# First layer norm by token rows and a transposing DMA in place of TensorE transposes, in an AdaLN block of linear attention and a gated MLP

## The chip, the cores and the metric

The kernel runs on one core of a Trainium2 chip. The metric is the device time of one execution in microseconds (us), the median of three runs. A profiled execution gives the trace; its span runs from the first to the last instruction of the core.

## The reference

x has 4 batches of 2048 tokens of 512 features. c (4 x 512) gives six modulation vectors of each batch. All data are f32; the kernel multiplies matrices as sums of products of f16 halves (a high half, and a low half that holds the rest).

```
mod = (silu(c) @ wmod).reshape(4, 6, 1, -1);  sa, ca, ga, sb, cb, gb = mod[:, 0..5]
ga, gb = sign(.) * max(|.|, 0.25)
h = layernorm(x) * (1 + ca) + sa
r, k, v = sigmoid(h @ Wr.T), h @ Wk.T, h @ Wv.T
scale[t] = sigmoid(decay) ** t
state = cumsum(k * v / clip(scale, 1e-10), over t) * scale
out = r * state, normalised over tokens and features of the batch, * gn_weight + gn_bias
x = x + ga * (out @ Wo.T)
h = layernorm(x) * (1 + cb) + sb
x = x + gb * (fwht(silu(h @ W1.T) * (h @ W3.T)) @ W2.T)
```

## The kernel before, in words

The work has two phases. The first (`phase1`, once in each engine's program) goes over 16 tiles of 512 tokens, numbered 0 to 15 here, four a batch (`t` counts them). Batch 0 is written out with `prep == "max"`, batches 1 and 2 are a hardware loop with `prep == "w13"`, batch 3 has `prep == "w2"`; a fifth pass (`prep == "none"`) finishes batch 3. Every engine runs its own list in order and waits on semaphores, so the order in the code is the order on the engine. The second phase (the MLP) starts at about 800 us and is all TensorE work.

In a tile TensorE makes v, k and r for each of four groups of 128 output features (`c` = 0 to 3), 12 matmuls of 512 columns each, so 36 a group. Operand `h1t` holds the normed and modulated tile, features on partitions, high and low half; there are two such buffers, used in turn. In batches 1 to 3 the output product of the tile of one batch earlier follows (48 matmuls, `L1732` to `L1734`).

How `h1t` is made for the next tile, before:
- VectorE takes the statistics of `xa` (the next tile, tokens on partitions), GpSimd the power -0.5 (`L571`), and VectorE subtracts the mean and multiplies by the spread (`normalise`, `L1082`), at the end of a tile.
- After group `c` = 1 of the following tile TensorE transposes `xa` in 16 pieces of 128 x 128, f32 (`transposes`, `L1574`), into banks 0 to 3. SyncE, which issues every DMA, waits for that (`t1_ready`) and loads the next x into `xa` (`L429`).
- ScalarE reads each bank twice with scale and bias per feature (`modulate1`, `L761` to `h_tmp`, `L763` to the high half). VectorE subtracts for the low half (`low_half`, `L1086`).

VectorE also does, for every group, the product of k and v (`L1349`), its weighting (`L1354`) and the scan over tokens (`L1362`), and frees the banks by it: the third product of a group waits for `kv_done` of the group before. In batch 0 it takes besides the maxima of 12 blocks of weights (`L1389`), four in each of tiles 0, 1 and 2; SyncE loads the blocks into two staging buffers by turns (`load_block`). In batch 3 TensorE mixes W2 (`mixing_slice`, `L1612`), for which SyncE loads a slice (`L425`).

Of the kernel before, what the change touches and what calls it, by code (L numbers as in the profile page):

```python
# [21 lines left out]
ALU = mybir.AluOpType  # L22
# [39 lines left out]
def adaln_block_kernel(nc, x, w_att, w13, w2t, c_t, w_mod, columns, identity, hadamard, mixing, out):  # L62
    with ExitStack() as ctx:
# [23 lines left out]
        h1t = [place(24 + 8 * i, [P, KC, 2 * T], F16) for i in range(2)]  # L87
# [5 lines left out]
        h_tmp = place(76, [P, KC, T])  # L93
        stage_a = place(86, [P, 2048])
# [30 lines left out]
        row_tmp = place(174, [P, 4, D])  # L125
# [6 lines left out]
        had_half = place(84.5, [P, P], F16)  # L132

# [90 lines left out]

        gates_dram = nc.dram_tensor("gates_scratch", [1, NB * D], F32).ap()
# [47 lines left out]
        h1_done = sem("h1_done")  # L273
        v_ready = sem("v_ready")
# [82 lines left out]
        def _(sp):  # L357
# [36 lines left out]

            def load_block(i):
# [12 lines left out]
            def phase1(b, wo, prep, last=False):  # L408
                for t in range(TPB):
                    n = b * TPB + t  # L410
                    if prep == "max" and t < TPB - 1:
                        load_block(KC * t)
                        load_block(KC * t + 1)
# [12 lines left out]
                    if prep != "none" and not (last and t >= TPB - 2):  # L426

                        sp.wait_ge(t1_ready, KC * (n + 2))
                        sp.dma_start(xa, x_tiles[n + 2]).then_inc(xa_in, 16)  # L429
                    if last and t >= TPB - 2:  # L430

                        if t == TPB - 2:
                            sp.wait_ge(t1_ready, KC * NT)
                        else:
                            sp.wait_ge(h1_done, KC * NT)
# [4 lines left out]
                    if prep == "max":  # L440
                        if t < TPB - 1:
                            load_block(KC * t + 2)
                            load_block(KC * t + 3)
# [112 lines left out]
        def _(pool):  # L556
# [90 lines left out]
            def phase1(b, qkv, wo, prep, last=False):  # L647
                for t in range(TPB):
                    n = b * TPB + t
                    if qkv:  # L650
# [3 lines left out]
                        if prep == "max" and t == TPB - 1:  # L654
                            pool.wait_ge(block_peak, 3 * KC + 2)
                            nc.gpsimd.partition_all_reduce(later_peak, later_own, P, RMAX).then_inc(later_all, 1)
                        if wo and t == 0:
                            batch_coefficients(b - 1)
                        for c in range(KC):
# [11 lines left out]
                            if prep == "max" and t == 0 and c == 1:  # L671
                                pool.wait_ge(peaks_done, 2)
                                nc.gpsimd.partition_all_reduce(peak_o, peaks_o, P, RMAX).then_inc(peak_all, 1)
                            if last and t == TPB - 1 and c == 1:
                                power2(1)
# [73 lines left out]
        def _(act):  # L749
# [3 lines left out]
            def modulate1(n, h_next, norm, b, chunks=range(KC)):  # L753

                for c in chunks:
                    act.wait_ge(t1_ready, KC * n + c + 1)

                    if not (isinstance(n, int) and n == 0):
# [4 lines left out]
                    nc.scalar.activation(h_next[:, c, 0:T], ps[c][:, :], ACT.Identity, scale=coef(ln_a, norm, b, c),  # L763
                                         bias=coef(ln_b, norm, b, c)).then_inc(h1_read, 1)

# [110 lines left out]
            def phase1(b, qkv, wo, prep, last=False):  # L876
                for t in range(TPB):
# [26 lines left out]
                    for c in range(KC):  # L904
# [3 lines left out]
                        if not (isinstance(g, int) and g < 2):  # L908
                            act.wait_ge(state_done, g - 1)
                        copy(kv_buf[:, c % 2, :], ps[bank_rkv(c, 0)][:, :],  # L910
                             un_v[:, KC * t + c:KC * t + c + 1]).then_inc(v_read, 1)
# [4 lines left out]
                        nc.scalar.activation(r_buf[:, c, :], ps[bank_rkv(c, 2)][:, :], ACT.Sigmoid, scale=un_qkv  # L916
# [3 lines left out]
                        if c == 1 and not (last and t == TPB - 1):  # L920
                            modulate1(n + 1, h1t[(t + 1) % 2], 0, b + (t + 1) // TPB)
# [137 lines left out]
        def _(dve):  # L1059
# [24 lines left out]

            def low_half(dst, src):
                return nc.vector.tensor_tensor(dst[:, T:2 * T], src, dst[:, 0:T], ALU.subtract)  # L1086
# [28 lines left out]
            def decay_factors():  # L1115
# [9 lines left out]
                nc.vector.tensor_scalar(un_v, fac, un_qkv, None, ALU.mult).then_inc(scales_done, 1)  # L1125
# [57 lines left out]
            for c in range(KC):  # L1183
# [4 lines left out]
                low_half(h1t[0][:, c, :], h_tmp[:, c, :]).then_inc(h1_done, 1)  # L1188
# [137 lines left out]
            def phase1(b, qkv, wo, prep, last=False):  # L1326
                for t in range(TPB):
                    n = b * TPB + t
                    if prep == "max" and t == TPB - 1:
                        block_maxima()  # L1330
# [12 lines left out]
                    if qkv:  # L1343
                        for c in range(KC):
# [3 lines left out]
                            dve.wait_ge(v_read, g + 1)  # L1348
# [612 lines left out]
```

## Time and profile before

| | |
|---|---|
| median of 3 runs | 2547.29 us (2547.02 to 2547.7) |
| the profiled execution | 2547.54 us |
| its span | 2545.7 us |
| TensorE busy | 2517.3 us, 99% |
| VectorE, ScalarE, GpSimd busy | 71%, 44%, 38% |
| granted TensorE clock | 0.999 of full speed |

The profiled execution took 1.84 us more than its span, and 0.25 us more than the median.

### The profile page before, as it was taken

To read this page: it belongs to the slowest core of one execution; us is meant where nothing else is said; L and a number is where in the kernel's file an instruction comes from. 1 tells how busy PE (TensorE), PEld (TensorE's weight loads), DVE (VectorE), ACT (ScalarE), POOL (GpSimd) and SP (SyncE) were. 2 spreads that over 40 slices of the span, in tenths; PEclk is the share of its full clock that TensorE was granted. 3 is DMA by queue.
4 is the path that set the end of the run, shared out by engine and by line. 5 is a ranking of instruction groups with operands and counts; after the bars stand their busy time and mean duration, and the time that the engine had idled before them with its cause. 6 is when DMAs were issued, how large, how long until landed. Compare 5 with 4: busy or idle time off the path is not lost.

```text
span 2545.7 us, 37405 instructions
## 1 busy us (share of the span) xinstructions
PE 2517.3 (99%) x14480; PEld 1425.6 (56%) x14480; DVE 1807.1 (71%) x2232; ACT 1119.2 (44%) x1618; POOL 961.1 (38%) x692
## 2 busy tenths in 40 slices
PE   7999999999999999999999999999999999999999
PEld 2444444444444746557475665747566574756656
DVE  8988878877776676767567675856767685676655
ACT  3235545445464354435435443443544444353433
POOL 0113435335555334226233423523342352344323
PEclk9999999999999999999999999999999999999999
DMA  7333342535447325323522532352253235324322
GB/s 276 124 133 112 112 174 95 190 128 171 152 163 283 103 102 200 112 89 111 190 101 102 200 112 92 108 200 97 103 193 116 88 108 203 102 102 155 119 84 73
DMA packets 104549, 348.68 MB, mean 137 GB/s; under 512 B 7348, under 2 KB 23092, under 8 KB 96824
## 3 DMA queue, kind: packets, MB, share of 16 engines
q1 hardware_dynamic: 104376, 346.29, 38.6%
q8 instruction: 118, 1.93, 0.3%
q14 instruction: 55, 0.45, 0.1%
HBM read 286.47 MB, written 59.79 MB: 136 GB/s over the span
## 4 chain that ended last, share of the span: by engine, by line
PE 90%; POOL 2%; DMA 1%; issue 1%; ACT 0%; DVE 0%; POOLq 0%; SPq 0%; ACTq 0%; DVEq 0%
PE bank L1773 15%; PE bank L1775 15%; PE bank L1777 15%; PE bank L1852 8%; PE bank L1851 8%; PE bank L1849 8%; PE bank L1566 5%; PE bank L1568 5%; PE bank L1567 5%; PE bank L1574 2%; PE bank L1732 1%; PE bank L1734 1%; PE bank L1733 1%; POOL arena L691 1%; PE bank L1612 1%
## 5 line engine op out<-in xcount | busy, mean ns | idle before, releaser
L1773 PE MATMUL bank<-arena 128*128 128x512 f16 x1792 | 679.2, 379 | 0.1
L1775 PE MATMUL bank<-arena 128*128 128x512 f16 x1792 | 679.2, 379 | 0.0
L1777 PE MATMUL bank<-arena 128*128 128x512 f16 x1792 | 679.2, 379 | 0.0
L751 ACT ACTIVATE arena<-bank 128x512 f32<-128x512 f32 (+1 forms) x502 | 297.2, 597 | 863.4 <-PE bank L1777 697.7
L1852 PE MATMUL bank<-arena 128*128 128x256 f16 x1792 | 488.5, 273 | 0.0
L1849 PE MATMUL bank<-arena 128*128 128x256 f16 x1792 | 488.5, 273 | 0.0
L1851 PE MATMUL bank<-arena 128*128 128x256 f16 x1792 | 488.4, 273 | 0.0
L751 ACT ACTIVATE arena<-arena 128x512 f16<-128x512 f32 (+4 forms) x392 | 356.5, 950 | 118.3 <-DVE arena L1509 39.6
L717 POOL TENSOR_TENSOR arena<-arena 128x512 f32<-128x512 f32 x64 | 95.2, 1487 | 607.8 <-DVE arena L1469 409.1
L1566 PE MATMUL bank<-arena 128*128 128x512 f16 x768 | 291.8, 380 | 5.0 <-DVE arena L1086 4.9
L1777 PEld LDWEIGHTS bank<-arena 128*128 128x128 f16 x1792 | 175.4, 98 | 211.3
L1568 PE MATMUL bank<-arena 128*128 128x512 f16 x768 | 291.8, 380 | 1.2 <-issue 1.2
L1567 PE MATMUL bank<-arena 128*128 128x512 f16 x768 | 291.7, 380 | 0.0
L1773 PEld LDWEIGHTS bank<-arena 128*128 128x128 f16 x1792 | 175.3, 98 | 204.1 <-ACT arena L751 0.6
L1775 PEld LDWEIGHTS bank<-arena 128*128 128x128 f16 x1792 | 175.4, 98 | 203.1
L744 POOL TENSOR_TENSOR arena<-arena 128x512 f32<-128x512 f32 x128 | 161.0, 1269 | 133.6 <-DVE arena L1524 133.6
L669 POOL TENSOR_TENSOR arena<-arena 128x512 f32<-128x512 f32 x64 | 87.6, 1375 | 290.4 <-DVE arena L1362 110.7
L1503 DVE TENSOR_TENSOR arena<-arena,bank 128x512 f32<-128x512 f32 x128 | 88.0, 687 | 151.8 <-PE bank L1777 151.8
L1851 PEld LDWEIGHTS bank<-arena 128*128 128x128 f16 x1792 | 175.3, 98 | 25.3
L1849 PEld LDWEIGHTS bank<-arena 128*128 128x128 f16 x1792 | 175.3, 98 | 25.1
L1852 PEld LDWEIGHTS bank<-arena 128*128 128x128 f16 x1792 | 175.3, 98 | 20.5
L720 POOL TENSOR_TENSOR arena<-arena 128x512 f32<-128x512 f32 x64 | 87.5, 1368 | 252.7 <-DVE arena L1516 252.7
(155 smaller groups left out, 3630.5 us busy)
## 6 DMA issues: line engine op xcount, KB each, us to landing
arena<-w_scratch SPq DMA_DIRECT2D x128, 896.0 KB, 4.6
arena<-w_scratch SPq DMA_DIRECT2D x112, 512.0 KB, 3.4
arena<-x SPq DMA_DIRECT2D x32, 1024.0 KB, 5.7
arena<-x_scratch SPq DMA_DIRECT2D x30, 1024.0 KB, 7.5
x_scratch<-arena SPq DMA_DIRECT2D x16, 1024.0 KB, 3.9
w_scratch<-arena SPq DMA_DIRECT2D x8, 1792.0 KB, 8.7
arena<-w SPq DMA_DIRECT2D x8, 1024.0 KB, 6.6
arena<-w2t SPq DMA_DIRECT2D x8, 1024.0 KB, 8.0
```

Of the source, the lines that this page charges most:

```text
L717: nc.gpsimd.tensor_tensor(s3, x, y, ALU.subtract).then_inc(s_done, 1)
L744: nc.gpsimd.tensor_tensor(channels(x1[u], tp, h), channels(x1[u], tp, h), two_chunks(act1[tp]), ALU.add).then_inc(y_done, 1)
L751: return nc.scalar.activation(dst, src, ACT.Copy, scale=scale)
L1566: nc.tensor.matmul(psum, a_hi, b_hi, start=(i == 0), stop=False)
L1567: nc.tensor.matmul(psum, a_hi, b_lo, start=False, stop=False)
L1568: last = nc.tensor.matmul(psum, a_lo, b_hi, start=False, stop=(i == len(pairs) - 1))
L1773: nc.tensor.matmul(psum[:, :], buf[:, kk, 2 * w, :], hop[:, h, 2 * kk, :], start=(first and kk == 0), stop=False, skip_group_check=True)
L1775: nc.tensor.matmul(psum[:, :], buf[:, kk, 2 * w, :], hop[:, h, 2 * kk + 1, :], start=False, stop=False, skip_group_check=True)
L1777: end = nc.tensor.matmul(psum[:, :], buf[:, kk, 2 * w + 1, :], hop[:, h, 2 * kk, :], start=False, stop=(last and kk == 1), skip_group_chec ...
L1849: nc.tensor.matmul(out_half, hi, w[:, :, q, 0, :], start=(first and q == 0 and tc == 0), stop=False, skip_group_check=True)
L1851: nc.tensor.matmul(out_half, hi, w[:, :, q, 1, :], start=False, stop=False, skip_group_check=True)
L1852: end = nc.tensor.matmul(out_half, lo, w[:, :, q, 0, :], start=False, stop=(last and q == PAIRS - 1), skip_group_check=True)
```

## The change

Tiles 0 and 1 keep the old way (with another layout of `h1t`). From tile 2 on:

- The scale `(1 + ca) * s` is no column any more but a row: VectorE makes it for the four batches in tile 0, SyncE writes the rows to DRAM, reads one back and spreads it over the partitions (`a_row`), and again at `t` = 2 for the next batch. `modulate_rows` subtracts the mean and multiplies by that row, in place of `normalise`.
- ScalarE makes the high half of each of four blocks of token rows (`high_rows`), VectorE the low half (`low_rows`), both in `h_rows`, tokens on partitions, f16.
- One transposing DMA of SyncE, 1 MB, turns `h_rows` into `h1t`. The x of the next tile is loaded ahead of it, once the low rows are done (`h1_done`), not once the transposes are (`t1_ready`). TensorE waits for `h1_in` at the tile's start.
- The shift `sa` leaves the operand. Its products with the three weights are made once by 96 small matmuls at the end of tile 0 (`shift_products`), scaled by VectorE in tile 1 (`shifts`), and added as bias where ScalarE and VectorE read v, r and k, from tile 2 on.
- The 12 block maxima are spread over tiles 0 to 3 (`BLOCK_TURNS`), and what follows them goes to `c` = 1 and `c` = 3 of tile 3.

```diff
             def load_block(i):
...
-                    if prep == "max" and t < TPB - 1:
-                        load_block(KC * t)
-                        load_block(KC * t + 1)
+                    if prep == "max":
+                        for i in {0: (0, 1), 1: (4, 5, 6), 2: (7, 8, 9), 3: (10, 11)}[t]:
+                            load_block(i)
...
-                    if prep != "none" and not (last and t >= TPB - 2):
-
-                        sp.wait_ge(t1_ready, KC * (n + 2))
-                        sp.dma_start(xa, x_tiles[n + 2]).then_inc(xa_in, 16)
+                    elif prep != "none" and not (last and t == TPB - 1):
+
+                        sp.wait_ge(h1_done, KC * (n + 2))
+                        if not (last and t >= TPB - 2):
+                            sp.dma_start(xa, x_tiles[n + 2]).then_inc(xa_in, 16)
+                        else:
+                            sp.sem_inc(passed, 1)
+                        sp.wait_ge(r_ready, KC * n)
+                        sp.sem_inc(passed, 1)
+                        sp.dma_start_transpose(h1t[(t + 1) % 2].rearrange("p l i (k t) -> p (l i k) t", t=P),
+                                               h_rows.rearrange("p l i d -> p (l i d)")).then_inc(h1_in, 16)
...
+            def high_rows(n):
...
+                for i in range(TC):
+                    act.wait_ge(ln_done, TC * n + i + 1)
+                    act.sem_inc(passed, 1)
+                    copy(h_rows[:, 0, i, :], xa[:, i, :], rstd[:, i:i + 1]).then_inc(h1_read, 1)
...
+            BLOCK_TURNS = ((0, 0), (0, 1), (0, 2), (0, 3), (1, 1), (1, 2), (1, 3), (2, 0), (2, 2), (2, 3), (3, 0), (3, 1))
+
+            def modulate_rows(tile, b):
+
+                dve.wait_ge(rows_in, 16 * (b + 1))
+                dve.sem_inc(passed, 1)
+                for i in range(TC):
+                    nc.vector.scalar_tensor_tensor(out=tile[:, i, :], in0=tile[:, i, :], scalar=mv[:, 2 * i:2 * i + 1],
+                                                   in1=a_row, op0=ALU.subtract, op1=ALU.mult).then_inc(ln_done, 1)
+
+            def low_rows(n):
+
+                for i in range(TC):
+                    dve.wait_ge(h1_read, KC * n + i + 1)
+                    dve.sem_inc(passed, 1)
+                    nc.vector.scalar_tensor_tensor(out=h_rows[:, 1, i, :], in0=xa[:, i, :], scalar=rstd[:, i:i + 1],
+                                                   in1=h_rows[:, 0, i, :], op0=ALU.mult, op1=ALU.subtract
+                                                   ).then_inc(h1_done, 1)
...
+                for i in range(3 * KC):
+                    dst = ps[0][:, 256 + 2 * NB * i:256 + 2 * NB * (i + 1)]
+                    o, c = divmod(i, KC)
+                    for k in range(KC):
+                        w = w_rkv[:, KC * o + k, P * c:P * (c + 1)]
+                        w_lo = w_rkv[:, KC * o + k, D + P * c:D + P * (c + 1)]
+                        nc.tensor.matmul(dst.rearrange("p (l b) -> p l b", l=2), w, shift_cols[:, k], start=(k == 0), stop=False)
+                        last = nc.tensor.matmul(dst[:, 0:NB], w_lo, shift_cols[:, k, 0, :], start=False, stop=(k == KC - 1))
...
-                            if c == 1 and not (final and t == TPB - 1):
-
-                                pe.wait_ge(ln_done, TC * (n + 2))
...
+                            if c == 1 and prep == "max" and t == 0:
+
+                                pe.wait_ge(ln_done, TC * 2)
+                                pe.wait_ge(h1_read, KC)
                                 for i in range(KC):
...
                                     transposes(i, xa, i).then_inc(t1_ready, 1)
```

The order of SyncE's queue in tiles 0 to 3, before (`w` and `w2t` are the blocks of weights, `x` at `L429` is the load of `xa`):

```order
13 L403 DMA arena<-w 128x2048 x2
14 L429 DMA arena<-x 128x4x512
15 L403 DMA arena<-w 128x2048 x4
16 L429 DMA arena<-x 128x4x512
17 L403 DMA arena<-w 128x2048 x2
18 L405 DMA arena<-w2t 128x4x512 x2
19 L429 DMA arena<-x 128x4x512
20 L405 DMA arena<-w2t 128x4x512 x2
```

And now, over the same stretch:

```order
13 L436 DMA arena<-w 128x2048 x2
14 L461 DMA arena<-x 128x4x512
15 L424 DMA rows_scratch<-arena 4x512
16 L418 DMA arena<-rows_scratch 128x512
17 L436 DMA arena<-w 128x2048 x5
18 L467 DMA arena<-x 128x4x512
19 L472 DMA_TRANSPOSE arena<-arena 128x32x128
20 L436 DMA arena<-w 128x2048
21 L438 DMA arena<-w2t 128x4x512 x2
22 L467 DMA arena<-x 128x4x512
23 L472 DMA_TRANSPOSE arena<-arena 128x32x128
24 L418 DMA arena<-rows_scratch 128x512
```

In tile 1 three blocks (the last three of row 17) go out before the x load; the transposing DMA stands behind the x load each time.

VectorE in tile 1, from the normalising of tile 2's x to the low half, before:

```order
84 L1082 TENSOR_SCALAR arena<-arena 128x512 x4
85 L1349 SCALAR_TENSOR_TENSOR arena<-bank,arena 128x512
86 L1354 SCALAR_TENSOR_TENSOR arena<-arena 128x512
87 L1362 SCALAR_TENSOR_TENSOR arena<-arena 128x512
...
95 L1242 SCALAR_TENSOR_TENSOR arena<-arena 4x2x512
96 L1389 TENSOR_REDUCE arena<-arena 128x1
97 L1349 SCALAR_TENSOR_TENSOR arena<-bank,arena 128x512
...
101 L1389 TENSOR_REDUCE arena<-arena 128x1
102 L1086 TENSOR_TENSOR arena<-arena 128x512 x4
```

And now (`L1166` is `modulate_rows`, `L1188` to `L1192` are `shifts`, `L1174` is `low_rows`):

```order
87 L1166 SCALAR_TENSOR_TENSOR arena<-arena 128x512 x4
88 L1464 SCALAR_TENSOR_TENSOR arena<-bank,arena 128x512
...
98 L1357 SCALAR_TENSOR_TENSOR arena<-arena 4x2x512
99 L1188 COPY arena<-bank 128x96
100 L1189 TENSOR_TENSOR arena<-arena 128x48
101 L1190 TENSOR_SCALAR arena<-arena 128x16
102 L1192 TENSOR_SCALAR arena<-arena 128x4 x16
103 L1464 SCALAR_TENSOR_TENSOR arena<-bank,arena 128x512
...
107 L1506 TENSOR_REDUCE arena<-arena 128x1
108 L1174 SCALAR_TENSOR_TENSOR arena<-arena 128x512 x4
```

One block maximum (row 96 before) is gone from the stretch, and 19 small instructions of `shifts` have come in its place.

## Rows read from the trace of the kernel before

**Rows 1.** The page: busy us of each engine, share of the span, instructions.

```profile
PE 2517.3 (99%) x14480; PEld 1425.6 (56%) x14480; DVE 1807.1 (71%) x2232; ACT 1119.2 (44%) x1618; POOL 961.1 (38%) x692
```

**Rows 2.** Waits of TensorE: line, releaser, us in total, times, longest.

```profile
PE bank L1582 <- DMA arena<-w_mod: 11.3, 2, 10.2
PE bank L1566 <- DVE arena L1086: 4.9, 1, 4.9
PE bank L1732 <- DVE arena L1086: 3.0, 3, 1.4
PE bank L1612 <- DMA arena<-w2t: 1.1, 1, 1.1
```

**Rows 3.** Timeline of TensorE in tile 1: start us, us, instruction.

```profile
77.61 0.39 PE L1566 MATMUL bank<-arena 128*128 128x512 f16 x1
...
85.49 0.65 PE L1592 MATMUL bank<-arena 4*128 4x4 f32 x8
...
93.85 1.91 PE L1574 MATMUL bank<-arena 128*128 128x128 f32 x16
95.60 0.38 PE L1566 MATMUL bank<-arena 128*128 128x512 f16 x1
95.82 0.38 PE L1567 MATMUL bank<-arena 128*128 128x512 f16 x1
```

**Rows 4.** The chain that ended last: transposes of tiles 5 and 6.

```profile
236.34 1.75 PE bank L1574 x16
279.53 1.75 PE bank L1574 x16
```

**Rows 5.** The chain that ended last: from tile 11's end to tile 12's mixing.

```profile
532.78 3.87 DMA x_scratch<-arena
538.05 13.22 DMA arena<-w2t
551.41 3.67 PE bank L1612 x8
```

**Rows 6.** Timeline of TensorE's weight loads at 85.5 us.

```profile
85.48 0.57 PEld L1592 LDWEIGHTS bank<-arena 4*128 4x128 f32 x8 [0.42 <-issue]
```

**Rows 7.** Timeline of VectorE in tile 1.

```profile
83.71 1.91 DVE L1082 TENSOR_SCALAR arena<-arena 128x512 f32<-128x512 f32 x4 [0.58 <-POOL arena L571]
85.54 0.74 DVE L1349 SCALAR_TENSOR_TENSOR arena<-bank,arena 128x512 f32<-128x512 f32 x1
...
88.42 0.15 DVE L1139 TENSOR_SCALAR arena<-bank 128x16 f32<-128x16 f32 x1
...
93.59 2.27 DVE L1389 TENSOR_REDUCE arena<-arena 128x1 f32<-128x2048 f32 x1
95.78 0.73 DVE L1349 SCALAR_TENSOR_TENSOR arena<-bank,arena 128x512 f32<-128x512 f32 x1
...
101.43 2.49 DVE L1086 TENSOR_TENSOR arena<-arena 128x512 f16<-128x512 f32 x4
```

**Rows 8.** Groups by line and form, 84 to 112 us: count, busy us, mean ns.

```profile
L1354 DVE SCALAR_TENSOR_TENSOR arena<-arena 128x512 f32<-128x512 f32 x3 | 2.3, 751 | 0.5 <-DVE arena L1349 0.3
```

**Rows 9.** Groups by line and form, whole span, ScalarE.

```profile
L751 ACT ACTIVATE arena<-arena 128x512 f16<-128x512 f32 x196 | 116.6, 619 | 48.2 <-DVE arena L1509 39.6 <-DVE arena L1516 8.5
L761 ACT ACTIVATE arena<-bank,arena 128x512 f32<-128x512 f32 x64 | 50.6, 790 | 7.0 <-DVE arena L1147 6.8
```

**Rows 10.** DMA issues, whole span: count, size, median us from issue to landing.

```profile
arena<-x SPq DMA_DIRECT2D x32, 1024.0 KB, 5.7
arena<-w_att SPq DMA_DIRECT2D x4, 1024.0 KB, 12.8
arena<-w_mid SPq DMA_DIRECT2D x4, 0.5 KB, 6.2
arena<-columns SPq DMA_DIRECT2D x1, 6.0 KB, 1.6
```

**Rows 11.** DMA in 4 to 12 us, a stretch with loads queued.

```profile
DMA packets 1605, 3.04 MB, mean 380 GB/s; under 512 B 53, under 2 KB 141, under 8 KB 1605
```

**Rows 12.** DMA issues in 236 to 244 us (tile 5).

```profile
arena<-x SPq DMA_DIRECT2D x1, 1024.0 KB, 9.3
```

More of the change, by code:

```diff
@@ L86, in adaln_block_kernel @@
         w_rkv = place(0, [P, 3 * KC, 2 * D], F16)
-        h1t = [place(24 + 8 * i, [P, KC, 2 * T], F16) for i in range(2)]
+        h1t = [place(24 + 8 * i, [P, 2, TC, KC * P], F16) for i in range(2)]
         xa = place(40, [P, TC, D])
@@ L93, in adaln_block_kernel @@
         h_tmp = place(76, [P, KC, T])
+        h_rows = place(76, [P, 2, TC, D], F16)
+        a_row = place(174, [P, D])
         stage_a = place(86, [P, 2048])
@@ L223, in row_blocks, with by_chunk, token_blocks @@
             return tile.rearrange("p (q two d) -> p two q d", two=2, d=P)[:, h]
+        def by_chunk(tile, half, k):
+            return tile[:, half, :, P * k:P * (k + 1)]
+        def token_blocks(tile):
+            return tile.rearrange("p (i t) -> p i t", t=P)
+        rows_dram = nc.dram_tensor("rows_scratch", [NB, D], F32).ap()
         gates_dram = nc.dram_tensor("gates_scratch", [1, NB * D], F32).ap()
@@ L919, in phase1 @@
                             split_w2(t - 1)
-                        if c == 1 and not (last and t == TPB - 1):
-                            modulate1(n + 1, h1t[(t + 1) % 2], 0, b + (t + 1) // TPB)
+                        if c == 1 and prep == "max" and t == 0:
+                            modulate1(1, h1t[1], 0, 0)
+                        elif c == 1 and not (last and t == TPB - 1):
+                            high_rows(n + 1)
                         if c == 1 and prep == "w2" and t > 0:
@@ L1658, in phase1 @@
                                     pe.wait_ge(mod_copied, 4)
-                                product(ps[bank_rkv(c, o)][:, :],
+                                product(token_blocks(ps[bank_rkv(c, o)][:, :]),
                                         [(w_rkv[:, KC * matrix + k, P * c:P * (c + 1)],
                                           w_rkv[:, KC * matrix + k, D + P * c:D + P * (c + 1)],
-                                          h[:, k, 0:T], h[:, k, T:2 * T]) for k in range(KC)]).then_inc(ready, 1)
+                                          by_chunk(h, 0, k), by_chunk(h, 1, k)) for k in range(KC)]).then_inc(ready, 1)
                             if c == 0 and prep == "w2" and t > 0:
@@ L1704, in phase1 @@
                             mod_rows_of((CB, GB))
+                            shift_products()
                     if prep == "none" and t == TPB - 1:
```

161 lines of the change are left out of this document (114 added, 47 removed).

## Prediction

> **What bounds the kernel now.** I read the page's busy times first: TensorE is busy 2517.3 of 2545.7 us [rows 1], so the idle time is 28.4 us in all. The waits of TensorE show where it is: 11.3 us for the first modulation weights, 4.9 us ahead of tile 0, and then almost nothing, 3.0 us in three places and 1.1 us for W2's first slice [rows 2]. So every microsecond taken from TensorE's list counts in full, and every new wait of TensorE does too. The other engines matter only by when they let TensorE go on.
>
> The timeline of tile 1 gives the unit prices: a product of 512 columns every 0.215 us (95.60 to 95.82), so 7.75 us for a group of 36 and 15.5 us for two, and 16 transposes in 1.75 us (93.85 to 95.60) [rows 3]. In tiles 5 and 6 the transposes stand 43.19 us apart and take 1.75 us each [rows 4].
>
> **What is removed.** The transposes of the x of tiles 2 to 15, 14 times 1.75: -24.5 us. The first f32 transposes (tiles 0 and 1) stay. One of the fourteen is not won: those of tile 12 lie inside a chain that doesn't depend on them. It goes from tile 11's output (stored from 532.78) to the load of W2's slice (538.05, 13.22 us) and to the mixing at 551.41, for which TensorE waits already [rows 5, 2]. TensorE arrives 1.75 us earlier and waits that much longer: +1.8, and nothing if the chain shortens too.
>
> **What TensorE gets.** 96 matmuls of 8 or 4 columns, each with its own 128 x 128 f16 weight load. No row has just that. The nearest are the small ones of L1592, a weight load of 128 columns and 4 moving ones: eight loads take 0.57 us, of which the last alone is some 0.14 (0.57 / 8 = 0.071 with its tail; (0.57 - 0.14) / 7 = 0.062 from one to the next) [rows 6]. 96 x 0.062 = 6.0, and 0.3 for the hand-over: +6.3 us. Bounds: f16 loads at two thirds of that, 4.2; a transpose's step of 1.75 / 16 = 0.109, 10.5 [rows 3].
> That the moving operand is now four runs of 128 columns I cost at nothing; should it cost 1%, 2304 matmuls x 2 ns would be 5 us, which the range holds.
>
> **What the new wait costs.** TensorE starts tiles 2 to 15 only when the transposing DMA has landed. I work out the window from the last low row to the end of TensorE's tile, in batch 0, where no output product gives cover.
> Tile 1: TensorE starts it at 77.61 + 6.3 = 83.9 (before: 77.61), ends group 0 at 91.6, has the small L1592 until 92.3, and ends group 1 at 100.0 and the tile at 115.5 [rows 3]. VectorE is the late engine here: before, its low half came at 101.43 to 103.9, 8 to 10 us behind TensorE's group 1 at 93.85 [rows 3, 7]. Now `modulate_rows` costs 4 x 0.70 (L1354's kind, 0.75 less overlap) in place of 1.85, +1.0 [rows 7, 8], but the later start of TensorE hides it: the first k product is ready at 89.1. Then 2.9 us (85.54 to 88.42) for the three operations of group 0, the wait for the channels until 92.3, 5.2 us up to 93.59's place, and `shifts` with 19 small operations at 0.07 to 0.17, 2.2 us, where a maximum of 2.2 us stood before [rows 7]. So group 1 starts at about 99.7, its three operations, a statistic and the maximum take 5.6 (95.78 to 101.43), and the four low rows 2.7: done at 108.0. ScalarE's high rows, 4 x 0.62 from 100.7 on, are ready by 103.2 [rows 9]. Window: 115.5 - 108.0 = 7.5 us.
> Tile 2: one maximum less, VectorE keeps up, and the window is 10 us. No window of batch 0 can be above 11, as high rows and low rows stand behind the end of group 1 (0.7 + 2.5 + 1.3 of the 15.5). Tile 3 has two maxima more, 4.4 us, less what VectorE has caught up: 8 us.
>
> **How long the DMA takes.** The trace has no transposing DMA. Let X be the time from the last low row to its landing. The x load goes out first, and behind it comes 1 MB in 256-byte pieces. Queued loads stream at 380 GB/s, 2.7 us for 1 MB [rows 11]. A load of x in 2 KB pieces lands in 5.7 us, one of the same size in pieces of 512 bytes (w_mid) in 6.2 [rows 10]; halving the piece once more I put at another 1 us, so 7.2. X = 0.4 (issue) + 2.7 + 7.2 = 10.3. Bounds: with the plain copy's rate it is 0.4 + 5.7 + 2.7 = 8.8, less when the queue is empty, 8; from above, the slowest 1 MB of the trace, w_att at 12.8 [rows 10], gives 0.4 + 2.7 + 12.8 = 15.9.
> With X = 10.3 TensorE waits 2.8 + 0.3 + 2.3 = 5.4 us in batch 0.
> The Trainium skill (DMA: Bandwidth & Descriptors, Latency and other measured facts) puts a transposing DMA at an effective 261 GB/s, about 30% under a contiguous one. By it 1 MB is 4.0 us of transfer, an estimate, and X would be about 9.4, the waits 3.3 us. No row here shows it.
>
> From tile 4 on the output product lies between, 10.3 us more: windows of about 20 us. Tile 5 is the tightest, as SyncE comes to it with 2.8 MB queued; the x load there, issued at 242.6, lands in 9.3 us, at 251.9 [rows 12]; a transposing DMA behind it lands at 254 to 260, against a tile end of 236.3 + 15.5 + 10.3 = 262.1 [rows 4]. Cost nothing; if that cover were gone, 11 tiles would pay each microsecond.
>
> **What is hidden.** ScalarE reads SBUF four times at 0.62 in place of eight reads of banks at 0.79 [rows 9], it only gains. VectorE has 0.3 us more in low rows, and 1 us in `modulate_rows`, under a tile of 41 us. The row's way over DRAM is done in tile 0, 30 us ahead of its use; SyncE stands still for it for 4 us with the block loads 2 and 3 behind, which VectorE wants 6 us later. Later rows stand behind the transposing DMA at t = 2 and are wanted some 15 us on. The reduction over partitions on GpSimd moves from tile 3's start to its second group, with the third group's `out` behind it, and VectorE asks for that only in the fourth.
>
> **Sum.** -24.5 + 1.8 + 6.3 + 5.4 = -11.0 us. Span 2534.7, profiled execution 2536.5, and the median stood 0.25 below it: 2536.
>
> **Rivals.**
> *The transposing DMA is as quick as a copy* (X = 8 to 8.8): waits of about 1 us, sum -15.5, 2532. For it: engines stream at 380 GB/s when fed [rows 11]. Against: pieces of 256 bytes, smaller than nearly all in the trace. Chance 0.2.
> *The DMA is slow enough to eat the gain*: X from 12.5 to 15.5. The waits are (X - 7.5) + (X - 10) + (X - 8) = 3X - 25.5, against a gain of 16.4 without them; they cancel at X = 14. Times 2542 to 2552. For it: w_att's 12.8 us [rows 10]; against: that one was queued. Chance 0.17.
> *Slower than before*: the same place with X above 15.7, where the three waits exceed 21.5 us, over 5 more than is gained. With X = 18 it is 28.5 - 16.4 = +12, 2559; above 20 tiles 4 to 14 begin to wait as well. It decides from X = 15.7. For it: nothing in the trace says how fast SyncE makes 4096 pieces. Chance 0.14.
> *Blocks one after another*: if each of the 32 blocks of 128 x 128 paid the landing of a small DMA, 1.6 us as columns [rows 10], X = 54; three tiles wait 45 and eleven 33, +480 us, about 3030. Chance 0.03. The Trainium skill (VectorE: DVE Perf Modes, The three transpose paths) gives 1309 ns for one 128 x 128 bf16 block through the DMA's crossbar; an estimate from it would be 42 us for 32 in a row.
> The forecast itself: 0.46.
>
> **Numbers.** About 0.2% (5 us) is what a measurement of this kernel tells from no change, so faster is below 2542.2. Faster: 0.46 + 0.2 less a little, 0.64; same: 0.16; slower: 0.2. Range 2528 (shift products at 4.2, no waits) to 2550 (X near 15); the likeliest case's own range is 2530 to 2542.
>
> **What would show it.** L1574's successor with 288 matmuls in place of 512; 96 small ones in 5 to 7 us at the end of tile 0; TensorE's waits for the transposing DMA three times, 2 to 3 us, ahead of tiles 2 and 4 and near none ahead of tile 3, and none later; the wait at the mixing of tile 12 at 2 to 3 us. It is wrong if the DMA takes more than 10 us from issue to landing, if TensorE waits in tiles 5 to 15, or if the 512-column products take longer than 0.2155 us apart.

## The result, and the profile after

The changed kernel takes 2543.26 us (median of 20 runs, 2539.58 to 2547.51), the kernel before 2547.74 us (20 runs, 2546.19 to 2549.65). The ratio is 0.9983, with a 95% interval of 0.9976 to 0.999: 4.5 us faster, less than half of the 11 us that I forecast, and inside the 0.2% that I had called no change. The profiled execution took 2543.43 us, its span is 2541.6 us, 4.1 us shorter than before.

The busy times on the page, against [rows 1]:

```profile
PE 2501.3 (98%) x14352; PEld 1402.6 (55%) x14352; DVE 1822.7 (72%) x2254; ACT 1087.6 (43%) x1562; POOL 971.8 (38%) x692
```

TensorE is 16 us less busy, but its idle time has grown from 28.4 to 40.3 us. The waits of TensorE name the new pauses (line, releaser: us in total, times, longest), against [rows 2]:

```profile
PE bank L1707 <- DMA arena<-w_mod: 11.3, 2, 10.4
PE bank L1691 <- DMA arena<-arena: 5.6, 3, 3.1
...
PE bank L1737 <- DMA arena<-w2t: 4.8, 1, 4.8
...
PE bank L1765 <- DVE arena L1551: 2.4, 1, 2.4
PE bank L1907 <- ACT arena L799: 1.6, 1, 1.6
```

The second row is the wait for the transposing DMA, as forecast. The row of W2's slice has grown from 1.1 to 4.8, and the rows of L1765 (the channel sums at the start of tile 4) and of L1907 (the start of the MLP) are new.

The timeline of TensorE from 75 to 82 us shows the shift products, and what comes behind them:

```profile
77.80 0.18 PE L1749 MATMUL bank<-arena 128*128 128x8 f16 x1
...
80.21 0.16 PE L1750 MATMUL bank<-arena 128*128 128x4 f16 x1
80.23 0.38 PE L1691 MATMUL bank<-arena 128*128 128x512 f16 x1
...
80.88 0.60 PE L1691 MATMUL bank<-arena 128*128 128x512 f16 x1
81.27 0.64 PE L1692 MATMUL bank<-arena 128*128 128x512 f16 x1
```

96 small products take 2.43 us, 0.025 each. But at 80.9 the products of 512 columns, until then 0.215 apart, go over to 0.43 apart. The same happens behind the wait of tile 4:

```profile
192.25 0.35 PE L1765 MATMUL bank<-arena 128*128 128x1 f32 x2 [2.38 <-DVE arena L1551]
...
193.54 0.62 PE L1693 MATMUL bank<-arena 128*128 128x512 f16 x1
193.95 0.64 PE L1691 MATMUL bank<-arena 128*128 128x512 f16 x1
```

This is the granted clock at its lower level, 1.2 in place of 2.4 GHz. The windows by stretch (us, busy by engine, then the granted clock, share and rate of the DMA) confirm it:

```profile
75.00:85.00 10.00, 10.00 (x118) 4.73 (x117) 9.77 (x17) 0.93 (x3) 2.33 (x2) 0.83 0.30 107
117.00:120.00 3.00, 3.00 (x15) 1.34 (x15) 3.00 (x3) 0.19 (x1) 1.27 (x1) 1.00 0.73 306
193.00:197.00 4.00, 4.00 (x13) 1.46 (x11) 3.64 (x6) 0.06 (x1) 0.00 (x0) 0.57 0.00 0
545.00:552.00 7.00, 5.17 (x6) 2.19 (x7) 1.41 (x2) 1.37 (x2) 0.00 (x0) 0.51 1.19 306
```

Before, the clock stood at full from 40 to 2541 us. Now there are three stretches at half: around 81, behind the small products (10 us at 0.83: 1.7 us lost), from 193.5, behind the wait of tile 4 (4 us at 0.57: 1.7 us), and from 545, across the pause at W2's mixing. In this execution the pause at 117, of 3.05 us, has none behind it.

SyncE's queue in tile 1 (start, us, instruction), against the x load of [rows 12], and the landing times of the DMAs, against [rows 10]:

```profile
107.20 0.38 SPq L467 DMA_DIRECT2D arena<-x  x1
107.71 7.12 SPq L472 DMA_TRANSPOSE arena<-arena  x1
114.88 0.56 SPq L436 DMA_DIRECT2D arena<-w  x1
```

```profile
arena<-x SPq DMA_DIRECT2D x32, 1024.0 KB, 5.9
arena<-arena SPq DMA_TRANSPOSE x14, 9.2
```

The chain that ended last, where [rows 5] has its part of before:

```profile
508.26 0.79 ACT arena L987
...
514.96 1.67 POOL arena L672
516.63 1.67 POOL arena L674
518.37 1.59 POOL arena L676
...
527.75 4.50 DMA x_scratch<-arena
...
533.66 13.04 DMA arena<-w2t
546.83 6.21 PE bank L1737 x8
```

and the steps of the same chain before that [rows 5] does not show:

```profile
514.62 0.70 ACT arena L916
...
521.03 1.41 POOL arena L624
522.44 1.40 POOL arena L626
523.92 1.33 POOL arena L628
```

The eight mixing products took 3.67 us before and 6.21 now, at half clock.

**Where 4.1 us come from.** Span after less before: transposes 14 x 1.75 = -24.5; shift products +2.4; waits for the transposing DMA +5.6; wait in tile 4 +2.4; wait at the mixing +3.7 (4.8 less 1.1), and the mixing at half clock +2.5; half clock at 81 and 194 +3.4; start of the MLP +1.4 (1.6 less 0.15; TensorE waits there for ScalarE, and ScalarE 3.6 us for the landing of a store, 2.2 before); an issue gap of 1.2 at 353 us of before is gone, -1.2. Sum -4.3.

### The profile page after: what moved, and what is told of

It reads as the page before. It is cut to its first block, busy times and chain, and to the rows that moved or that the text cites. A ratio compares the mean times of both kernels' runs of the same rounds, so it can differ in the third digit from the quotient of the medians.

```text
span 2541.6 us, 37308 instructions
## 1 busy us (share of the span) xinstructions
PE 2501.3 (98%) x14352; PEld 1402.6 (55%) x14352; DVE 1822.7 (72%) x2254; ACT 1087.6 (43%) x1562; POOL 971.8 (38%) x692
## 4 chain that ended last, share of the span: by engine, by line
PE 91%; POOL 3%; DMA 3%; issue 1%; DVE 1%; ACT 1%; SPq 0%; POOLq 0%; ACTq 0%; DVEq 0%
PE bank L1907 15%; PE bank L1909 15%; PE bank L1911 15%; PE bank L1986 8%; PE bank L1983 8%; PE bank L1985 8%; PE bank L1691 6%; PE bank L1693 6%; PE bank L1692 6%; PE bank L1866 1%; PE bank L1867 1%; PE bank L1868 1%; POOL arena L739 1%; PE bank L1699 1%; DMA arena<-arena 1%
## 5 line engine op out<-in xcount | busy, mean ns | idle before, releaser
L1907 PE MATMUL bank<-arena 128*128 128x512 f16 x1792 | 679.8, 379 | 1.6 <-ACT arena L799 1.6
L799 ACT ACTIVATE arena<-arena 128x512 f16<-128x512 f32 (+4 forms) x448 | 391.7, 919 | 125.9 <-DVE arena L1634 39.6
L1907 PEld LDWEIGHTS bank<-arena 128*128 128x128 f16 x1792 | 175.0, 98 | 205.9 <-ACT arena L799 2.1
```

Of the source, the lines that this page charges most:

```text
L799: return nc.scalar.activation(dst, src, ACT.Copy, scale=scale)
L1907: nc.tensor.matmul(psum[:, :], buf[:, kk, 2 * w, :], hop[:, h, 2 * kk, :], start=(first and kk == 0), stop=False, skip_group_check=True)
```

## The experiments

Each ran beside the kernel before on the same chip. "To before" is the difference of the two medians; the changed kernel itself stands at -4.5.

| kernel | median us | ratio to before, 95% interval | to before |
|---|---|---|---|
| e1_scales_late | 2539.78 | 0.9968 (0.9956 to 0.998) | -8.5 |
| e2_w2_ahead | 2535.24 | 0.9953 (0.9939 to 0.9967) | -13.0 |
| e4_no_shift | 2540.07 | 0.997 (0.9958 to 0.9981) | -8.2 |
| e6_maxima_alone | 2556.33 | 1.0031 (1.002 to 1.0042) | +8.1 |
| e3_halves | 2547.4 | 0.9998 (0.9989 to 1.0007) | -0.8 |
| e5_transpose_first | 2560.74 | 1.0051 (1.0037 to 1.0064) | +12.5 |
| e8_late_and_ahead | 2534.35 | 0.9945 (0.9932 to 0.9959) | -13.9 |
| e7_all | 2537.32 | 0.9956 (0.9943 to 0.997) | -10.9 |
| e9_rows_early | 2545.57 | 0.999 (0.9981 to 0.9999) | -2.7 |
| e10_early_late_ahead | 2534.49 | 0.9946 (0.9932 to 0.9959) | -13.8 |
| e11_before_ahead | 2547.0 | 0.9994 (0.9985 to 1.0003) | -1.3 |
| e12_maxima_old | 2565.36 | 1.0069 (1.0055 to 1.0083) | +17.1 |
| e14_reduction_last_alone | 2541.02 | 0.9976 (0.9967 to 0.9985) | -6.9 |
| e15_reduction_last_ahead | 2532.01 | 0.9937 (0.9924 to 0.9951) | -15.9 |
| e13_reduction_last | 2525.37 | 0.9911 (0.9898 to 0.9925) | -22.6 |

The intervals reach 2 to 3.5 us to either side, and the changed kernel was measured apart from these runs. A difference of some 3 us between two rows therefore rests on what the traces show, not on the medians alone.

### The two pauses that I had not counted: e1, e2, e8, e11

**e1_scales_late.** VectorE makes the MLP's scales at the very end of tile 3, behind `modulate_rows`. In the changed kernel they stand ahead of the statistics of the next x and of `gn_mv`, the mean and variance of the batch, which L1765 waits for:

```diff
-                            if prep == "max" and t == TPB - 1 and c == KC - 1:
-                                ffn_scales()
...
                             modulate_rows(xa, b + (t + 2) // TPB)
+                        if prep == "max" and t == TPB - 1:
+                            ffn_scales()
```

> The changed kernel, but VectorE works out the MLP's scales (ffn_scales, some 3.3 us of small operations) after modulate_rows at the end of tile 3, not in tile 3's last group ahead of the statistics. Theory P (the moved reduction makes batch 0's sums late): TensorE's wait of 2.4 us for gn_mv in tile 4 goes, and with it the stretch of 3.4 us at half clock that began right behind it (1.7 us), so 4.1 us less than the changed kernel, about 2539. Rival Q (the half-clock stretches come by chance and have nothing to do with TensorE's pauses): the wait goes, 2.4 us, but a stretch at half clock stays in tile 4 or thereabouts, about 2541. Rival R (the reduction on GpSimd itself, 9 us without any other work of GpSimd, is what is late): the wait shrinks by less than 1 us.

4.0 us better than the changed kernel. Of the wait at L1765 (2.4) two small ones are left in tile 4, 0.8 and 0.4 us; the mixing still waits 4.7. The half clock from 193.5 is gone too, but a stretch of it has come behind the wait at 117. So the run shows what the wait was, and not what the clock follows.

**e2_w2_ahead.** SyncE issues the load of W2's first slice right behind the issue of tile 11's store, not behind its landing:

```diff
-                    if prep == "w2":
+                    if prep == "w2" and t > 0:
...
+                        if ahead and t == TPB - 1:
+                            sp.wait_ge(prep_lo, 2 * 3 * TPB)
+                            sp.dma_start(stage_a.rearrange("p (a b) -> p a b", a=HC), w2_cols[0]).then_inc(prep2_in, 16)
...
-            with sp.Fori(1, 3) as b:
+            with sp.Fori(1, 2) as b:
                 phase1(b, True, "w13")
+            phase1(2, True, "w13", ahead=True)
```

> The changed kernel, but SyncE issues the first load of W2's slice at the end of tile 11, behind the x1 store and ahead of the x load and of the store of the MLP weights, not behind both. Theory P (tile 12's wait is the end of a chain from tile 11 that the change doesn't shorten): the load lands before TensorE comes to the mixing, the wait of 4.8 us goes, and the half-clock stretch of 6.8 us that began in it (2.5 us beyond the wait) goes too: 7 us less than the changed kernel, about 2536. Rival Q (half-clock stretches by chance): 4.8 us less, about 2538.5, with a stretch somewhere else. Rival S (the wait is for TensorE's banks, not for the load): no change in tile 12.

8.5 us better: the wait of 4.8 is gone from TensorE's list, and the lower clock around it too; here as well a stretch of half clock has come behind the wait at 117.

**e8_late_and_ahead**, both edits:

> Both single edits so far in one kernel: the scales of the MLP behind the fourth tile's last group, and W2's first slice loaded ahead of tile 12. If the two costs are separate, they add: 3.5 and 8.0 us off the changed kernel, 2532, with two stretches of half clock fewer. If the half clock only moves to the next pause, 2 to 4 us of it come back and the time is 2534 to 2536.

Together they give 9.4 us, where the two alone add up to 12.5; the missing 3.1 us are within the intervals. **e11_before_ahead** makes the edit of e2 in the kernel before:

> The kernel before with one edit, W2's first slice loaded ahead of tile 12. There TensorE waits 1.1 us at the mixing, with no stretch of half clock beside it, so my theory gives 1 us: 2546.5, not to be told from no change. If the slice's early load is worth something by itself (as in the changed kernel, where it was worth 8.0 us), it shows here as 2540 to 2544.

1.3 us, not to be told from no change, and about what TensorE waited there before (1.1). So but for about 1 us the 8.5 us of e2 are no gain that was open all along: they are the change's own loss.

### The parts of the change: e4, e6, e12

**e4_no_shift** leaves 84 of the 96 shift products out:

```diff
-                    for k in range(KC):
-                        w = w_rkv[:, KC * o + k, P * c:P * (c + 1)]
-                        w_lo = w_rkv[:, KC * o + k, D + P * c:D + P * (c + 1)]
-                        nc.tensor.matmul(dst.rearrange("p (l b) -> p l b", l=2), w, shift_cols[:, k], start=(k == 0), stop=False)
-                        last = nc.tensor.matmul(dst[:, 0:NB], w_lo, shift_cols[:, k, 0, :], start=False, stop=(k == KC - 1))
+                    w = w_rkv[:, KC * o, P * c:P * (c + 1)]
+                    last = nc.tensor.matmul(dst.rearrange("p (l b) -> p l b", l=2), w, shift_cols[:, 0], start=True, stop=True)
```

> The changed kernel with 12 small matmuls of the shift products in place of 96, so the shift in v, k and r is not the reference's. Theory P: TensorE saves 84 x 0.025 = 2.1 us, and the half-clock stretch that begins 0.7 us after the small matmuls in the changed kernel (1.7 us) does not come: 3.8 us less than the changed kernel, about 2539.5. Rival Q (clock by chance): 2.1 us less, a stretch of 3.4 us stays near 81 us. Rival T (the first f32 products with 4 columns, 70.8 to 77.8 us, bring the stretch on, not the small ones): as Q, the stretch stays.

3.7 us better: 2.1 of it are the products. The stretch of half clock at 81 us is gone and one at 114 has come; the one at the mixing is shorter (the eight products take 5.37 us in place of 6.21). TensorE comes to the transposing DMA earlier and waits 6.6 us for it in place of 5.6; what is taken ahead of a wait partly comes back in it.

**e6_maxima_alone** takes only the new places of the maxima, of the reduction and of the scales into the kernel before:

```diff
-                        if prep == "max" and t == TPB - 1:
+                            if prep == "max" and t == TPB - 1 and c == 1:
                             pool.wait_ge(block_peak, 3 * KC + 2)
                             nc.gpsimd.partition_all_reduce(later_peak, later_own, P, RMAX).then_inc(later_all, 1)
```

> The kernel before with one part of the change alone: the block maxima over tiles 0 to 3, the reduction on GpSimd in tile 3's second group and the scales in its last. Theory P: TensorE waits 1 to 3 us for gn_mv in tile 4, perhaps with a half-clock stretch behind it: 1 to 5 us slower than before, 2549 to 2552. Rival U (the late sums of tile 4 come from the transposing DMA's wait at tile 4's start or from modulate_rows, not from the maxima): no wait in tile 4, time as before within 1 us.

8.1 us slower. The waits of TensorE name the place, the same as in the changed kernel:

```profile
PE bank L1629 <- DVE arena L1427: 6.5, 1, 6.5
```

Ahead of what TensorE waits for, VectorE there waits 5.3 us for GpSimd's output behind the reduction and then makes the scales for 3.3 us.

**e12_maxima_old** is the reverse, the changed kernel with the maxima, the reduction and the scales at their places of before (twelve maxima in three tiles):

> The changed kernel with the maxima back over three tiles, and the reduction over partitions and the scales back at their places of before. TensorE's wait in tile 4 (2.4 us and the half clock behind it) should go, and the low rows of tile 3 come 4.4 us earlier, so that its wait for the transposing DMA (2.3 us) goes too; but VectorE has 2.2 us more ahead of the low rows in tile 1 and up to 2.2 in tile 2: waits for the transposing DMA of 5 to 6 us and 2 to 3 us there. Sum -6 + 4.5: 2541 to 2544, about the changed kernel's time. If the spreading is worth nothing in the new norm, as it cost 8 us in the old one, the time is 2535 to 2539.

21.6 us worse than the changed kernel, which neither of my two theories had. The waits of VectorE from 41 to 214 us say why:

```profile
DVE arena L1508 <- DMA arena<-w2t: 12.4, 1, 12.4
DVE arena L1508 <- DMA arena<-w: 9.6, 1, 9.6
DVE arena L1363 <- POOL arena L717: 7.4, 1, 7.4
```

In tiles 1 and 2 two block loads now stand behind the transposing DMA, which waits for the low rows; VectorE waits 22 us for those blocks. So the new places cost 8 us in the kernel before, and the old ones 21.6 us in the changed kernel. The old places with the two loads moved ahead of the transposing DMA were not run, so that the spreading itself is needed is not shown.

### The transposing DMA: e5, e3, e7

**e5_transpose_first** exchanges the x load and the transposing DMA in SyncE's queue.

> The changed kernel with the transposing DMA ahead of the x load in SyncE's queue, nothing else. My sum had 2.7 us of its landing as the x load's transfer ahead of it. If that holds, the transposing DMA lands 2 to 3 us sooner, the three waits of TensorE (5.6 us) fall to about 1 us, and the time to 2538 to 2540; x then lands some 7 us later, which nothing wants before the end of the tile. If the x load runs beside it on engines that have room, only its issue of 0.5 us is won: waits of about 4.5 us, and the time 0.5 to 1.5 us lower.

The first theory was near on the landing, and both were wrong on the time. The transposing DMA goes faster (SyncE's queue in tile 1, and the median landing of 14, 9.2 before):

```profile
107.30 5.72 SPq L469 DMA_TRANSPOSE arena<-arena  x1
```

```profile
arena<-arena SPq DMA_TRANSPOSE x14, 6.8
```

TensorE's waits for it fall to 2.2 us. Yet the kernel is 17 us worse than the changed one, as x comes later, and VectorE's next statistics stand ahead of all that closes a batch. Its timeline at the end of tile 7:

```profile
352.11 2.47 DVE L1144 BATCH_NORM_STATS2 arena<-arena 128x6 f32<-128x512 f32 x4 [3.52 <-DMA arena<-x]
```

and the waits of TensorE (4.6, 4.5 and 4.3 us at the start of tiles 4, 8 and 12, the last two in one row):

```profile
PE bank L1764 <- DVE arena L1564: 8.8, 2, 4.5
PE bank L1764 <- DVE arena L1550: 4.6, 1, 4.6
```

From tile 2 to the mixing of tile 12 TensorE's waits have together grown from 12.8 to 23.1 us, and between 40 and 700 us the half clock takes up 27 us in place of 14.

**e3_halves** cuts the DMA in two, high half ahead of the x load:

```diff
-                        sp.wait_ge(h1_done, KC * (n + 2))
+                        sp.wait_ge(h1_read, KC * (n + 2))
...
+                        sp.dma_start_transpose(h1t[(t + 1) % 2][:, 0].rearrange("p i (k t) -> p (i k) t", t=P),
+                                               h_rows[:, 0].rearrange("p i d -> p (i d)")).then_inc(h1_in, 16)
+                        sp.wait_ge(h1_done, KC * (n + 2))
...
+                        sp.dma_start_transpose(h1t[(t + 1) % 2][:, 1].rearrange("p i (k t) -> p (i k) t", t=P),
+                                               h_rows[:, 1].rearrange("p i d -> p (i d)")).then_inc(h1_in, 16)
```

> The changed kernel with its transposing DMA cut in two of 0.5 MB: the high half goes out as soon as the four high rows are ready (102.7 in tile 1, 4.5 us ahead of the low rows), then the x load and the low half once the low rows are done. If the three waits of TensorE for the transposing DMA (5.6 us) come from its size, with SyncE busy for some 7 us on it and 9 to 10 us to its landing, each half takes SyncE 3.5 us and the low half lands 4 to 6 us after its issue: the three waits fall to under 1 us together and the time falls by 4 to 6 us against the changed kernel, to 2537 to 2539. If the landing is a fixed delay behind the x load and not a matter of size, the waits stay at 5 to 6 us and the time with them.

The waits for it stayed (6.0 us), x came later, and the waits of tile 4 and of the mixing grew to 4.2 and 5.4. SyncE's queue shows why, in tile 1, and in tile 3 for the high half:

```profile
105.19 5.19 SPq L469 DMA_TRANSPOSE arena<-arena  x1
110.43 0.57 SPq L473 DMA_DIRECT2D arena<-x  x1
111.04 5.92 SPq L476 DMA_TRANSPOSE arena<-arena  x1
```

```profile
170.80 1.85 SPq L469 DMA_TRANSPOSE arena<-arena  x1
```

Half the size takes 1.85 us to issue where no other load is under way, and 5.2 to 5.9 with a 1 MB load ahead of it. So the size is only part of it. **e7_all** joins this to e1 and e2:

> The transposing DMA in two halves, the scales behind the fourth tile's last group and W2's first slice ahead of tile 12, all three. If the waits explain what the changed kernel lost, TensorE is left without any pause of over 1 us between 40 us and 800 us, no stretch of half clock stands behind one, and the time is the sum of the parts: 2543.3 - 3.5 - 8.0 - 5 = 2526 to 2529, which is close to 2547.7 - 24.5 + 2.4. If something else in the new operand or the bias costs TensorE time, it stays above 2532 with its waits gone.

It is 3.0 us slower than e8, which has the whole DMA. TensorE still waits 5.9 us for the DMA, so neither forecast, both of which took those waits as gone, was put to the test.

### What stands behind the DMA waits: e9, e10, then e14, e15, e13

**e9_rows_early.** In batch 0 the high and low rows come behind group 0, and weight block 6 behind the transposing DMA:

```diff
-                        elif c == 1 and not (last and t == TPB - 1):
+                        elif c == (0 if prep == "max" else 1) and t + (prep != "max") > 0 and not (last and t == TPB - 1):
                             high_rows(n + 1)
...
+                            if c == 0 and prep == "max" and t > 0:
+                                low_rows(n + 1)
```

> The changed kernel with the high and low rows of batch 0's tiles 1 to 3 made one group of features earlier (behind group 0, not group 1), and the load of weight block 6 moved behind the transposing DMA of tile 1, as it would hold SyncE up to 104.6. The transposing DMA stays whole and behind the x load. If TensorE waits for it because the low rows come late (windows of 6 to 9.5 us against 9 to 10 us of issue and landing), it now goes out 3 to 7 us sooner, the three waits (5.6 us) vanish, and the time falls by 5 to 7 us, to 2536 to 2538. If VectorE's order is what matters, the products of k and v come later by 2.7 us and TensorE waits for them instead: the time stays at 2542 or above.

TensorE's waits for the transposing DMA fall from 5.6 to 0.2 us, and nothing is won: the wait in tile 4 has grown from 2.4 to 9.2 us.

```profile
PE bank L1769 <- DVE arena L1555: 9.2, 1, 9.2
```

VectorE's timeline shows what that hangs on, and GpSimd's what is ahead of it:

```profile
186.03 0.69 DVE L1365 BATCH_NORM_STATS2 arena<-arena 128x6 f32<-128x512 f32 x1 [7.90 <-POOL arena L716]
```

```profile
166.64 1.27 POOL L716 TENSOR_TENSOR arena<-arena 128x512 f32<-128x512 f32 x1 [6.43 <-issue]
173.80 0.39 POOL L723 PARTITION_ALL_REDUCE arena<-arena  x1 [5.89 <-DVE arena L1480]
184.74 2.48 POOL L716 TENSOR_TENSOR arena<-arena 128x512 f32<-128x512 f32 x2 [10.55 <-issue]
```

The reduction's own span is rough (0.39 us), but between GpSimd's outputs on either side lie 16.8 us (167.9 to 184.7), about 15 of them behind the last block maximum (169.5). The output of group 2 stands behind it, VectorE's statistic of that behind the output, and with it the scales, the next statistics and the closing of the batch. **e10_early_late_ahead** adds e1 and e2, and the wait is still 6.3 us:

> The earlier rows of batch 0 together with the two edits that were found to add up to 2534.4: scales of the MLP behind the fourth tile's last group, W2's first slice ahead of tile 12. If the waits are independent, 5 to 7 us come off 2534.4: 2527 to 2529.5, no pause of TensorE over 1.5 us from 40 us to the end of the first phase but the three of the fifth pass, and no stretch of half clock there. If one of the new orders only moves the wait, it is 2531 or above.

In e10 the scales no longer stand ahead of what TensorE waits for, which took 2.9 of the 9.2 us away. Behind the other 6.3 is VectorE's wait for the same output of GpSimd:

```profile
184.56 0.69 DVE L1369 BATCH_NORM_STATS2 arena<-arena 128x6 f32<-128x512 f32 x1 [8.24 <-POOL arena L720]
```

Whether the reduction or VectorE's load is behind it was still open. **e14_reduction_last_alone** is the changed kernel with the reduction behind group 3 (the tile's last output) and the scales in tile 4:

```diff
-                            if prep == "max" and t == TPB - 1 and c == 1:
+                            if prep == "max" and t == TPB - 1 and c == KC - 1:
                                 pool.wait_ge(block_peak, 3 * KC + 2)
...
-                            if prep == "max" and t == TPB - 1 and c == KC - 1:
+                            if scales_here and t == 0 and c == 2:
                                 ffn_scales()
```

> The changed kernel with GpSimd's reduction over partitions behind its last output of tile 3 (group 3, not group 1), and the scales that VectorE makes of it in tile 4 behind group 2. If the reduction is what holds the output of group 2 and with it VectorE's statistics, TensorE's wait in tile 4 (2.4 us and the half clock behind it) goes and the three waits for the transposing DMA stay at 5.6 us: 4 us off, 2538.5 to 2540.5, as with the scales late. If VectorE is simply full in batch 0, the wait stays at 1.5 us or more and the time at 2542 to 2544.

The wait of tile 4 is gone, those for the DMA stay (5.9), and the mixing waits 5.9: 2.4 us won, less than expected. In the changed kernel the wait at L1765 needs both things at once. The reduction makes VectorE wait 3.5 us for the output of group 2,

```profile
183.71 0.69 DVE L1363 BATCH_NORM_STATS2 arena<-arena 128x6 f32<-128x512 f32 x1 [3.52 <-POOL arena L714]
```

and the scales behind it take 3.3 us. TensorE waits 2.4, so moving the scales alone (e1) or both (e14) ends the wait. **e15_reduction_last_ahead** adds W2's early load, **e13_reduction_last** the early rows on top:

> The same with W2's first slice loaded ahead of tile 12: the two pauses outside batch 0's DMA waits are gone, 5.6 us of waits for the transposing DMA stay. 8 us less than e14_reduction_last_alone: 2531 to 2534.

> The same as e15_reduction_last_ahead with the rows of batch 0 a group earlier, so that no wait for the transposing DMA is left either. If the reduction is what gave the time back in tile 4, TensorE has no pause above 1 us from 40 to 700 us, and the 5.6 us show at last: 2525 to 2528. If VectorE's load in batch 0 is the bound below, a wait of 4 us or more for VectorE stays in tile 3 or 4 and the time is 2530 to 2534.

2532.0 and 2525.4. From the one to the other the waits for the transposing DMA go and nothing comes in their place: 6.6 us, where the trace of e15 has 5.6 us of them and a stretch of half clock. e10 and e13 tell the reduction from the rest. The scales stand behind TensorE's wait in both, and with the reduction moved the wait of 6.3 us is gone and the time 8.8 us lower. So it was the reduction, and not VectorE's load. The waits of TensorE above 0.4 us in e13, but for the two at the start:

```profile
...
PE bank L1875 <- DVE arena L1207: 3.0, 3, 1.4
PE bank L1916 <- ACT arena L805: 1.7, 1, 1.7
PE bank L1700 <- DVE arena L1470: 0.5, 1, 0.5
```

and the clock from 41 to 700 us, at full:

```profile
41.00:700.00 659.00, 656.93 (x3109) 299.80 (x3108) 571.13 (x764) 283.94 (x362) 271.31 (x200) 1.00 0.56 173
```

This version beats both kernels: 22.6 us under the one before, close to what the transposes are worth less the shift products (24.5 - 2.4 = 22.1). W2's early load alone gave the kernel before 1.3 of them (e11).

## Why the prediction was wrong

The mechanism was right in its main term, and the sum was 6.7 us too good (-11.0 against -4.3). By its steps:

- **What is removed**, 24.5 us: right. Tiles 5 to 7 are 41.44 us long in place of 43.19, and e13 gets nearly all of it.
- **What TensorE gets**, +6.3: mis-sized, it was 2.4. I took the step of an f32 product with its weight load (0.062) for an f16 one (0.025) [rows 6]; my lower bound, 4.2, was too high as well. The Trainium skill (TensorE: Matmul & The Clock Gate, in "Wait — 56ns, not 53.3ns?") says that the step never falls below about 25 ns however few columns move; the trace agrees, 2.43 us for 96. The 3.9 us too much hid as much of the other errors by luck: without it the miss is 10.6 us.
- **The four runs of 128 columns**, at nothing: right, the products stay 0.2155 apart.
- **What the new wait costs**, +5.4: measured 5.6 (3.05, 0.2 and 2.3, where I had 2.8, 0.3 and 2.3). My X of 10.3 was 9.7 in tile 1 (107.2 to 116.9). But its parts were wrong, so that the sum came near is in part luck. SyncE alone is busy 7 us with it, which I had not thought of, and the DMA's own pace depends on the load beside it. And w_mid's 0.5 KB [rows 10], from which I took the cost of small pieces, is no size of a piece: in the trace of before that load is the only one from 560 to 566 us, with 509 packets of 2 KB or more among 534. My rivals of a copy's speed and of a slow DMA are both out. One sign of being wrong did come: the transposing DMA issued at 374 us took 13.0 us to land, over the 10 that I had named, with no wait of TensorE for it.
- **What is hidden** failed: I let the reduction on GpSimd cost nothing, as VectorE wants the third output "only in the fourth" group. VectorE had to wait 3.5 us for that output. Right behind it stand the scales (3.3 us), whose new place I had not counted either, and what TensorE waits for lies at the end of VectorE's list: 2.4 us in tile 4. e6 shows 6.5 us of it without the new norm. It was also the next bound below the DMA waits: e9 took those away and got nothing, e13 got 6.6 us with the reduction moved.
- **The mixing**, +1.8, failed too: I held the chain to be of fixed length. TensorE did come some 1.8 us earlier against it, but the chain from tile 11's last ScalarE row to the issue of W2's slice took 25.4 us (508.26 to 533.66) in place of 23.4 (514.62 to 538.05). GpSimd's three combining steps there take 1.6 to 1.7 us each, 1.3 to 1.4 before, which makes 0.8 us, and the store 4.5 in place of 3.87 [rows 5]. The steps lie beside `modulate_rows`, which takes 6.64 us there, `normalise` 5.60; that the one slows the other is argued, not tested, and why the store is slower is open. The half clock across the pause cost 2.5 us more.
- **The clock** was missing in the sum. Stretches at 1.2 GHz stand behind or across two of the new pauses and behind the small products: 5.9 us in this execution (1.7 + 1.7 + 2.5), as much as the waits for the DMA. Where it falls changes from kernel to kernel: behind the wait at 117 in e1, e2 and e8, not in the changed kernel; at 81 not in e1, e2, e8, e13, e14 and e15, which have the same 96 small products. What brings each stretch on is not shown. This may be why the changed kernel's runs lie 8 us apart (2539.6 to 2547.5), the five of e13 2; no run shows more on that.

The miss of 6.7 us adds up: shift products -3.9, waits for the DMA +0.2, tile 4 +2.4, mixing +4.4 (3.7 + 2.5 - 1.8), half clock at 81 and 194 +3.4, start of the MLP +1.4, the issue gap of before -1.2. It is thus not in the disputed DMA, on which nearly all of my rivals turned, but in two places beside it that I had put at nothing and at a constant, and in the clock.

## What to carry to other kernels

When the bound engine gets a new wait, price the pause twice: its length, and the lower clock that may come behind it. Look also for the wait that stands next: moving work off TensorE shortens its time to every meeting point, and the next-latest chain (here a reduction over partitions in front of an output on GpSimd) takes the gain. Take waits away in pairs: one alone (e9) can show nothing although it is worth 6.6 us once the other is gone (e13).

## What the runs showed of the hardware

- A transposing DMA of 1 MB between SBUF places keeps SyncE's queue busy 6.7 to 7.8 us behind an x load in the changed kernel and lands 8.7 to 9.8 us after its issue (12 of 13; the other 11.0 and 13.0). With the x load behind it (e5) it is 4.7 to 5.7 and 6.7 to 7.4 us (12 of 14). One of 0.5 MB (e3) takes 1.8 to 1.9 and 4.3 to 6.2 us with no load just ahead of it, 5.1 to 6.1 and 7.2 to 8.7 right behind one of 1 MB. The Trainium skill (DMA: Bandwidth & Descriptors, Latency and other measured facts) gives 261 GB/s for one with a non-contiguous middle dimension, an estimated 4.0 us for 1 MB; no run here came near that, the best is 6.7 us from issue to landing.
- A reduction over 128 partitions of four columns costs GpSimd 13.5 to 16.5 us in its list (178.4 to 191.9 in e13, 169.5 to 184.7 in e9, 181.6 to 198.1 in e14), of which the trace shows 0.4 to 0.7 as busy.
- 96 f16 products of 8 and 4 columns, each with its own weights, start 0.025 us apart.
